# A transformer layer's opening on TensorE: filler products from the frame's constants, begun at entry and mostly wide

### What does this kernel compute?

```python
x = x + attn(layernorm(x), Wqa, Wqb, Wkva, Wkvb, Wout, bout)
x = x + moe(layernorm(x), wi, bi, wo, bo, lora_A, lora_B, gate_w, gate_b)
# attn: 16 query heads, 4 key/value heads, head size 8
q = rope(h @ Wqa @ Wqb);  k, v = split(h @ Wkva @ Wkvb);  k = rope(k)
w = softmax(where(causal, -inf, q @ k.T * D ** -0.5));  out = (w @ v) @ Wout + bout
# moe: 8 experts that share wi and wo; the gate is the softmax score sum of the top 2
inter = h @ wi.T + bi + (h @ lora_A[e].T) @ lora_B[e].T
out += gate_e * (relu(inter) @ wo.T + bo)
```

### What was edited?

Fillers multiply the constant 1.0 tiles that the frame itself prepares at entry; the `warm` tile, its clearing and its semaphore go, and ScalarE's first exponential reads the constant 0.0. The opening has eight fillers of 512 columns ahead of x in place of four of 512 and three of 128; one of 512 after each half of x in place of four and one of 128; two of 512 in place of eleven of 128 after the weight products; and one of 512, where there was none, between the key/value and the query products. The twelve of 512 after the query products stay.

```diff
--- before.py
+++ after.py
@@ -127,7 +127,6 @@
         mask_b = sb("mask_b", [P, 2, HALF], BF16)
         mask_t = sb("mask_t", [P, 2, HALF], BF16)
         neg_half = sb("neg_half", [P, KT])
-        warm = sb("warm", [P, BANK], BF16)
         warm_out = sb("warm_out", [P, 1])
 
 
@@ -235,7 +234,7 @@
         x_in = [sem("x_in0"), sem("x_in1")]
         wa_in, tab_in, big_in, row_in, y_out = sem("wa_in"), sem("tab_in"), sem("big_in"), sem("row_in"), sem("y_out")
 
-        warm_ready, parts_padded = sem("warm_ready"), sem("parts_padded")
+        parts_padded = sem("parts_padded")
         ident_done, setup = sem("ident_done"), sem("setup")
 
         centring, wqkv_full, wkv_done, wq_done = sem("centring"), sem("wqkv_full"), sem("wkv_done"), sem("wq_done")
@@ -358,8 +357,7 @@
             act.dma_start(wa[:, :], w_a).then_inc(wa_in, 16)
             act.dma_start(tab[:, :], tables).then_inc(tab_in, 16)
 
-            act.wait_ge(warm_ready, 1)
-            nc.scalar.activation(warm_out[:, :], warm[:, 0:1], ACT.Exp)
+            nc.scalar.activation(warm_out[:, :], nc.const_aps.tensor(0.0, [P, 1], F32), ACT.Exp)
 
             for half in range(2):
                 act.wait_ge(xt_full, half + 1)
@@ -474,7 +472,6 @@
         @block.vector
         def _(dve):
 
-            nc.vector.memset(warm[:, :], 0.0).then_inc(warm_ready, 1)
             nc.vector.memset(q_parts[:, :, MAX_ROW:BLOCK_ROW], 0.0)
             nc.vector.memset(q_parts[:, :, PAD_ROW:ROWS], 0.0)
             nc.vector.memset(k_parts[:, :, MAX_ROW:BLOCK_ROW], 1.0)
@@ -902,32 +899,33 @@
                     last = nc.tensor.transpose(bank(A_BANK)[:, t * P:(t + 1) * P], o_sb[:, t * P:(t + 1) * P], ident_f[:, :])
                 last.then_inc(a_full, 1)
 
+            ones, one_rows = (nc.const_aps.tensor(1.0, [P, cols], BF16) for cols in (P, BANK))
+
             def keep_warm(n, warm_bank, cols=BANK):
 
                 for _ in range(n):
-                    nc.tensor.matmul(bank(warm_bank)[:, 0:cols], warm[:, 0:P], warm[:, 0:cols], start=True, stop=True)
-
-            pe.wait_ge(warm_ready, 1)
-            keep_warm(4, HEAD_WARM)
-            keep_warm(3, HEAD_WARM, P)
+                    nc.tensor.matmul(bank(warm_bank)[:, 0:cols], ones, one_rows[:, 0:cols], start=True, stop=True)
+
+            keep_warm(8, HEAD_WARM)
             pe.wait_ge(ident_done, 1)
             for half in range(2):
                 pe.wait_ge(x_in[half], 16)
                 for i in range(2):
                     last = nc.tensor.transpose(bank(half)[:, i * P:(i + 1) * P], x_sb[:, 2 * half + i, :], ident_f[:, :])
                 last.then_inc(xt_full, 1)
-                keep_warm((4, 1)[half], HEAD_WARM, P)
+                keep_warm(1, HEAD_WARM)
 
             pe.wait_ge(centring, 3)
             nc.tensor.matmul(bank(6)[:, 0:2 * G * D], wa_centred[QL:QL + KVL, :], wa[QL:QL + KVL, P:P + 2 * G * D],
                              start=True, stop=True)
             nc.tensor.matmul(bank(7)[:, 0:P], wa_centred[0:QL, :], wa[0:QL, P:2 * P], start=True, stop=True).then_inc(wqkv_full, 1)
-            keep_warm(11, HEAD_WARM, P)
+            keep_warm(2, HEAD_WARM)
             pe.wait_ge(xt_done, 2)
             pe.wait_ge(wkv_done, 1)
             for t in range(KT):
                 last = nc.tensor.matmul(kv_ps[:, t, :], x_t[:, t * P:(t + 1) * P], wqkv[:, P:P + 2 * G * D], start=True, stop=True)
             last.then_inc(kv_full, 1)
+            keep_warm(1, HEAD_WARM)
 
             pe.wait_ge(wq_done, 1)
             for j in range(KT):
```

### Where does the old version spend its time?

How to read it: one execution, slowest core, us unless ns; L and a number is a source line. 1 busy time by engine, 2 the same in 40 slices (tenths; PEclk the granted TensorE clock), 3 DMA queues, 4 the chain that set the end, 5 groups by cost and what they waited for, 6 DMA issues and landing times.

```text
span 55.8 us, 1295 instructions; the slowest of 8 cores (51.7 to 55.8 us)
## 1 busy us (share of the span) xinstructions
PE 46.8 (84%) x498; PEld 30.4 (54%) x498; DVE 34.0 (61%) x111; ACT 26.1 (47%) x58; POOL 10.7 (19%) x38
## 2 busy tenths in 40 slices
PE   1946999999989794779999965998999979999910
PEld 0315689933456483545554542652547556888900
DVE  3206931269549999999970999700228699729340
ACT  0821420017269634488599298497333072590000
POOL 4980190003300007347150000000000500000000
DMA  0497882000000000000000000000000000000003
GB/s 0 126 242 129 233 288 68 0 0 0 0 0 0 12 0 0 0 0 6 12 0 0 0 0 0 12 0 0 0 0 0 0 0 18 0 0 0 0 3 91
DMA packets 1126, 1.73 MB, mean 31 GB/s; under 512 B 128, under 2 KB 992, under 8 KB 1120
## 3 DMA queue, kind: packets, MB, share of 16 engines
q1 hardware_dynamic: 720, 1.39, 10.2%
q10 hardware_dynamic: 400, 0.26, 1.4%
HBM read 1.51 MB, written 0.13 MB: 29 GB/s over the span
## 4 chain that ended last, share of the span: by engine, by line
PE 52%; DVE 28%; DMA 7%; ACT 4%; issue 3%; DVEq 1%; ACTq 0%
DVE neg_max L611 23%; PE ps L908 15%; DMA x_sb<-x 7%; PE ps L1054 6%; PE ps L892 4%; PE ps L1046 4%; ACT probs L408 3%; PE ps L929 3%; PE ps L1061 3%; PE ps L917 2%; PE ps L935 2%; PE ps L802 2%; PE ps L924 1%; PE ps L1030 1%; PE ps L1019 1%
## 5 line engine op out<-in xcount | busy, mean ns | idle before, releaser
L611 DVE TENSOR_REDUCE neg_max<-ps 128x2 f32<-128x1024 f32 (+1 forms) x12 | 13.9, 1218 | 1.8 <-PE ps L854 1.8
L908 PE MATMUL ps<-warm 128*128 128x512 bf16 (+1 forms) x48 | 12.2, 402 | 1.2 <-DVE warm L477 1.2
L408 ACT ACTIVATE probs<-ps 128x1024 f32<-128x1024 f32 (+1 forms) x12 | 10.1, 885 | 3.2 <-PE ps L877 3.2
L908 PEld LDWEIGHTS ps<-warm 128*128 128x128 bf16 x48 | 5.2, 128 | 5.4 <-issue 3.2
L892 PE MATMUL ps<-probs,v_aug 128*32 128x256 f32 (+3 forms) x128 | 7.0, 309 | 0.3 <-ACT probs L408 0.3
L866 PE MATMUL ps<-q_max_t,k_t 64*128 64x256 bf16 (+3 forms) x64 | 4.2, 232 | 1.3 <-DVE neg_max L611 0.9
L295 POOL TENSOR_TENSOR rstd<-ve,neg_half 128x4 f32<-128x4 f32 (+1 forms) x2 | 1.8, 902 | 17.2 <-DVE ve L696 14.6
L849 PE MATMUL ps<-k_t,q_t 64*128 64x256 bf16 (+1 forms) x32 | 4.6, 328 | 0.6 <-DVE neg_max L611 0.4
L802 PE MATMUL ps<-ident_b,q_parts 128*128 128x128 bf16 x32 | 3.1, 221 | 1.4 <-ACT q_t L399 0.7
L892 PEld LDWEIGHTS ps<-probs,v_aug 128*32 128x32 f32 x128 | 2.7, 108 | 2.3 <-ACT probs L408 1.1
L399 ACT ACTIVATE q_t<-ps 128x512 bf16<-128x512 bf16 (+1 forms) x5 | 2.5, 512 | 3.3 <-PE ps L802 3.3
(11 more groups left out here) (150 smaller groups left out, 82.0 us busy)
## 6 DMA issues: line engine op xcount, KB each, us to landing
wbig<-w_big SPq DMA_DIRECT2D x1, 902.0 KB, 7.6
x_sb<-x SPq DMA_DIRECT2D x2, 128.0 KB, 3.8
row_sb<-rows SPq DMA_DIRECT2D x1, 132.0 KB, 7.5
wa<-w_a ACTq DMA_DIRECT2D x1, 96.0 KB, 4.0
tab<-tables ACTq DMA_DIRECT2D x1, 92.0 KB, 4.0
y<-y_sb SPq DMA_DIRECT2D x1, 64.0 KB, 1.6
y<-y_sb ACTq DMA_DIRECT2D x1, 64.0 KB, 1.6
```

Source lines behind the costliest of these rows:

```text
L408: nc.scalar.activation(probs[:, g % 2, :, BANK * k:BANK * k + n], score_banks("exp", g, k)[:, :, 0:n], ACT.Exp, scale=SCALE).then_inc(exp_ ...
L611: nc.vector.tensor_reduce(out, src, AX.X, ALU.max, negate=True).then_inc(max_read, 1)
L908: nc.tensor.matmul(bank(warm_bank)[:, 0:cols], warm[:, 0:P], warm[:, 0:cols], start=True, stop=True)
```

### How long did it take before?

| what | value |
|---|---|
| time, median of 3 | 57.54 us |
| the profiled execution: its own time | 57.69 us |
| the same: span of its slowest core (core 1) | 55.8 us |
| spans of the others but core 3 | 54.5 to 55.7 us |
| mean granted TensorE clock, each core | 0.995 to 1.000 |
| core 1: busy PE, DVE, ACT, POOL | 84%, 61%, 47%, 19% |
| core 1: PE at L908 (fillers), all of the kernel | 12.2 us in 48 products |
| core 1: first seven fillers (4 of 512 columns, 3 of 128) | 1.19 to 3.40 us |
| core 1: steps between 512-column fillers at 11.65 to 13.77 us | 0.41 to 0.44 us |
| core 1: `rstd` by GpSimd (L295), then `rope_k` (L517) | 6.74 to 7.83 us, 7.86 to 8.16 us |

### Faster or slower?

Run time went down by 5.5%.

The changed kernel takes 54.50 us (median of 4 executions, 54.46 to 54.53) against 57.54 us: a ratio of 0.9454, 95% interval 0.9412 to 0.9496, or 3.0 us less.

A forecast was written before the change was run, and what follows sets the result against it. It took TensorE in program order, at half rate on most cores, to bound the opening and VectorE's maxima the later stages. 55.8 less 4.1, plus 0.77, about 0.5 and 1.9 us gave 54.9 us, range 53.9 to 57.0.

The forecast's parts named there:

- Most cores run the opening at the lower rate though the clock column reads 1.000: Opening up to about 15 us: TensorE runs at half rate on most cores; key/value products 1.71 us against 0.89 on core 3.
- All cores rise between 4 and 7 us: Opening: with dense work before x, all cores were expected to reach TensorE's upper rate somewhere between 4 and 7 us.
- The eight wide fillers cost the slowest core nothing: Entry: eight fillers of some 0.43 us end at about 4.2 us, before x lands on core 1 at 4.58 us.
- The sum, 53.0 us of span and 54.9 us of time: Whole kernel: core 1's 55.8 less 4.1 plus 0.77, about 0.5 for late risers, then 1.9 us between span and time.
- the 0.77 us for an x that lands late: Entry: the part of core 3's 4.1 us lead due to x landing earlier, added back for core 1's later x.
- 0.5 us for a core that rises only after the weight products: Opening: about 0.5 us more for cores whose rate rises only after the weight products, taking the span to 53.0 us.
- VectorE's rope scaling would set the pace: Opening: at the upper rate, fillers and products shrink until VectorE's rope scaling sets the pace, as nearly on core 3.
- One core that stays slow gives 57.7 us: Strongest way to no gain: one core slow until the twelve fillers pays for wider fillers, giving 57.7 us; no separate chance.
- Later stages unchanged: After the opening: the later stages are bound by VectorE's maxima and keep their time.

### Why was the prediction right?

The main cause: TensorE computed the opening at half rate on most cores, and eight wide fillers back to back from 0.78 to 4.35 us, ahead of the transposes of x, bring nearly every core to the full rate by about 6.6 us. With only that entry changed, and the old fillers left behind x, executions without a late core took 54.16 and 54.36 us, and 30 of 32 cores were early. With only the fillers behind x changed, the time stayed at 57.81 us (ratio 1.0041, 0.9989 to 1.0092). There 59 of 80 cores were late, which here means a span over 53.5 us. With the eight wide entry fillers put in as well, but begun at 1.19 us as in the kernel before, no core of 32 was late and the time was 55.03 us. So it is the longer row of entry fillers that raises the rate, and not its earlier start.

- **Most cores run the opening at the lower rate though the clock column reads 1.000.** Right. The kernel before had 157 late cores of 200, and each of 25 executions had at least three. Without fillers behind x a core that had risen fell back, and there the column does show it: granted 0.50 with query products of 1.05 us. On core 1 before they take the same 1.05 us, and the column reads 1.00. The Trainium skill, "TensorE: Matmul & The Clock Gate" (Part 1: The HAM clock gate), says that the throttled state is the default and that activity releases it; the cores of this case agree in that each begins at the lower rate and rises in the course of its work. When it rises isn't told by TensorE being busy: core 4 before was busy from 1.19 us on and still took 1.71 us for its key/value products, from 7.66 us. The same section warns that the profiler's events for this clock have been seen to be unreliable; durations of 1.05 us under both 1.00 and 0.50 agree with that.
- **All cores rise between 4 and 7 us.** Right in the profiled execution: the last of them, core 4, at about 6.6 us. Over 10 executions of the change 79 of 80 cores were early.
- **The eight wide fillers cost the slowest core nothing.** Wrong. The prediction read this from core 1 before, whose x landed at 4.58 us. After the change, the chain of the slowest core begins with the eight fillers, up to 4.35 us, while VectorE read its x from 3.38 us on. Fillers that begin at 1.19 us end 0.44 us later and took 55.03 us. The step failed because x lands at another time in each core and execution (3.81 and 4.58 us in cores 3 and 1 of the one trace of before), so no core's arrival is the slowest core's for good. Whether fewer than eight would raise the rate as surely and end sooner wasn't tried.
- **The sum, 53.0 us of span and 54.9 us of time.** 0.4 us too long: 52.6 and 54.50. The mis-sized term is the 0.77 us for an x that lands late, added to the 51.7 us of the one early core before, core 3. What stood in its place was the end of the fillers: it let the first transpose start at 4.35 us, 0.40 us later than the 3.95 us of core 3 before. The other term, 0.5 us for a core that rises only after the weight products, came out right in size, partly by luck. From the first transpose of x to the first transpose of the bf16 parts core 4 took 7.86 us (12.21 less 4.35) against 7.31 (11.26 less 3.95) on core 3 before, 0.55 more, but only 0.26 of that is the weight products (1.03 against 0.77 us). The added filler ahead of the query products, 0.22 us, is in it too, and the sum has no term for it.
- **VectorE's rope scaling would set the pace.** Wrong: on core 4 after the change, VectorE's last table was ready at 7.30 us, and the key/value products ended at 8.57. The opening is still bound by TensorE in order.
- **One core that stays slow gives 57.7 us.** Right as a time: it happened in one execution of ten, which took 57.65 us with one core at 55.7. That core wasn't profiled, so the steps that led to 57.7 are not shown.
- **Later stages unchanged.** Right: from the transposes of the bf16 parts to the end 40.3 us before (55.8 less 15.54) and 40.4 after (52.6 less 12.21).

Which part of the change does what: the entry raises the rate; fillers behind x keep it, or carry over the cores that have not risen yet. Without any filler there, 17 of 64 cores were late and the time was 56.61 us. The constants are worth about 0.5 us, since the entry fillers start and end sooner. The width of the entry fillers counts for nothing measurable: 31 narrow ones in their place took 54.55 us. Whether the fillers behind x have to be wide is open: 1 late core of 80 against 2 of 32 with narrow ones.

### What carries over to other kernels?

Judge TensorE's rate by the duration of one repeated product, on every core, and not by a clock column or the slowest core alone; a core of the same execution that ran early (51.7 against 55.8 us here) prices a warm-up before it is written. Put fillers back to back on TensorE from entry until about when the first input lands, and count what they take beyond it, since products wait for them in program order. Then keep a filler in each gap behind it, and count late cores over many executions: with eight cores, one late core sets the time (57.65 in place of 54.5 us).

### What did the runs show of the hardware?

- The mean granted clock doesn't tell a core that rises late: core 1 before has 1.000 with durations of the lower rate up to 14 us. It was lowered where a core had risen and then fell, as on cores 0 and 2 of the profiled execution without fillers behind x (0.968, spans 53.1 and 52.6 us). Over the eight executions of that kernel 13 of 64 cores have a mean of 0.963 to 0.968, with spans of 52.5 to 53.1 us that don't count as late, and four have 0.937 or 0.938, with 54.5 to 54.9 us.
- TensorE being busy without a gap didn't raise the rate on every core. Core 1 before had no idle time from 4.72 us to its rise at about 14 us (4.04 us busy of 4.04, 2.90 of 2.90 and 2.42 of 2.42; the last two stretches are below), most of it at the lower rate:

```profile
8.76:11.66 2.90, 2.90 (x19) 2.45 (x17) 0.55 (x3) 0.00 (x0) 0.00 (x0) 1.00 0.04 12
11.66:14.08 2.42, 2.42 (x9) 0.88 (x8) 2.20 (x12) 1.41 (x5) 0.47 (x1) 1.00 0.00 0
```

  On core 4 before x had landed when the seven entry fillers ended, so TensorE had no pause at entry either. It was busy from 1.19 us on (after the stretches below also 2.66 us of 2.66, up to 7.66 us):

```profile
1.19:3.40 2.21, 2.21 (x7) 0.85 (x8) 0.70 (x5) 1.49 (x2) 1.97 (x7) 1.00 0.60 193
3.40:5.00 1.60, 1.59 (x10) 1.23 (x10) 1.53 (x10) 0.42 (x2) 0.71 (x5) 1.00 1.14 157
```

  Still its key/value products, from 7.66 us, took 1.71 us, the duration of the lower rate. So the idle wait for x isn't what kept the rate down there; it is the longer row of entry fillers that made the difference (from 1.19 to 4.79 us, no core of 32 late). Much of the work behind 3.40 us was float32 products and transposes, while the entry fillers, narrow or wide, are bf16. Whether the type is the reason wasn't tried.
- With the same program and nearly the same start, cores rise over 2 us apart: in the change's profiled execution core 1 had risen by its filler at 4.50 us (0.38 us in the trace, pipeline included, against 0.63 for the same filler on core 4), core 4 at about 6.6.
